# Reordering TensorE's steps inside a block of an attention kernel: both score pairs ahead of the weighted sum

## The chip, the cores and the metric

The kernel runs on one core of a Trainium2 chip. The metric is the device time in microseconds (us) of one execution; a kernel is run several times and the median is quoted. One further execution is profiled, and its trace is what the rows below come from.

## The reference

The reference normalises `x` (4 batches, 1024 positions, 128 channels), and adds two things to it: 16-head attention with head width 8 and a per-head bias that depends on the distance of positions, and a mixture of 8 experts with low-rank additions. The change touches the attention alone:

```python
xn = _layernorm(x, axis=-1)
qkv = xn @ W_qkv + b_qkv
scores = einsum('bhtd,bhsd->bhts', q, k) * scale + bias
w = softmax(scores, axis=-1)
y = einsum('bhts,bhsd->bhtd', w, v)
out = x + (y @ W_proj + b_proj) + ffn(xn)
```

## The kernel before, in words

A first phase (some 211 us) normalises, makes queries, keys and values and runs the experts. The second phase, where the change lies, does attention for 32 units one after the other; a unit `v` is a pair of heads of one batch. It is written by hand, one instruction stream for each engine, with semaphores between them; each engine works strictly in the order of its stream.

A unit has 8 blocks (`i`, `NT = 8`), one for each tile of 128 keys. In a block TensorE does four kinds of work:

- **Scores** (`scores`, L1145, matmuls on L1154): for each half `c` of the queries (512 of them) the scores of both heads, into a pair of PSUM banks. There are two pairs (banks 0 and 1, banks 2 and 3), used in turn; `items` (L1055) lists who uses them, and `wait_pair` (L1129) waits until the user two places earlier in that list is done. ScalarE takes the exponential of a pair (L1287, `n = 2 * i + c`, 128 x 1024) into one of 8 slots of `probs`; GpSimd then multiplies the diagonal tile by a factor (L1118).
- **Halves of the maximum** (`ring_halves`, L1160, matmuls on L405): scores of later units over 512 keys, four in a block, into three banks used in turn (`RING_BANKS`). VectorE reduces each to a maximum of a row (L442). A half may be written when the reduction three halves earlier is done (`ring_wait`, L445). These maxima are subtracted in the softmax, so they run one to two units ahead.
- **Weighted sum** (`weigh`, L1169, matmuls on L1182): the exponentials of two blocks ago (`LAG = 2`) times the values, in two parts of 256 queries, summed in bank 7 over three units.
- **Turns** (transposes). In block 2 (`Y_STEP`) of every third unit the finished sum of the last three units, which ScalarE has copied out of bank 7 (`copy_y`, L1264), is transposed (`turn_y`, L1193) and copied again (`copy_yt`, L1268). VectorE takes a reciprocal of it in block 5 (L1302). In block 6 (`MAX_STEP`) of every unit the maxima of the next unit are transposed (`turn_maxima`, L483) and copied by ScalarE to `m_rows` (`copy_maxima`, L492). Both turns use a score bank pair, so they stand in `items` too.

SyncE's queue (SP) then carries `m_rows` in two transfers into the next unit's staged queries (`stage_maxima`, L452). The first scores of that unit wait for both (`m_staged`, L1150). Behind these two, SP has the staging of the unit after (`stage`, L375), which waits for the last scores of the unit whose place it takes.

The streams are unrolled for the first 5 and the last 3 units; 8 rounds of a loop of three units lie between (`units`, L1071). In unit 30 from block 4 on, and in unit 31, no halves are left; in unit 31 TensorE also transposes and projects the finished heads (`turn_heads`, L1197, and `project`, L1210).

Before the change, the order in a block of TensorE's stream is: scores 0, weighted sum part 0, halves 0 and 1, turns, weighted sum part 1, scores 1, halves 2 and 3. ScalarE's stream has the copies for the turns between the block's two exponentials (L1277 to L1282).

Of the kernel before, what the change touches and what calls it, by code (L numbers as in the profile page):

```python
# [56 lines left out]
LAG = 2  # L57
# [29 lines left out]
def wait(eng, sem, value):  # L87

    if isinstance(value, int) and value <= 0:
        return  # L90
    eng.wait_ge(sem, value)
# [230 lines left out]
def number(t, v):  # L322
    return t * RING + v


def slot_of(v):
    return v % RING


def fill(t, v):  # L330

    return t + (v // RING + 1)
# [658 lines left out]
def phase2(nc, sem, psum, values, heads_out, ident, ident_b, k_stage, q_stage, v_stage, factor,  # L991
           acc, wp, out, steps):

    with ExitStack() as ph:
# [32 lines left out]
        Y_STEP, MAX_STEP = 2, 6  # L1027
# [3 lines left out]
        def beyond(t, v):  # L1031
            return isinstance(t, int) and v >= UNITS

        def final(t, v):
            return isinstance(t, int) and v == UNITS - 1

        def begins(v):
            return v % RING == 0

        def earlier(t, v):  # L1040

            return t + v // RING - 1

        def ring_count(t, v, part, n):

            return number(t, v) * (2 * RINGED) + (FIRST + part * RINGED + n)

        def ring_bank(v, part, n):
            return RING_BANKS[(v * 2 * RINGED + part * RINGED + n) % RING]

        def target(t, v, part):

            return None if beyond(t, v + 1 + part) else (t, v + 1 + part)

        def items(v):  # L1055

            row = []
            for i in range(NT):
                turns = []
                if i == Y_STEP and begins(v) and v:  # L1060
                    turns.append(("y", 0, 0))
                if i == MAX_STEP and v + 1 < UNITS:
                    turns.append(("m", 0, 0))
                row += [("s", i, 0)] + turns + [("s", i, 1)]
            return row

        def pair_of(v, item):

            return 2 * ((sum(len(items(w)) for w in range(v)) + items(v).index(item)) % 2)
# [22 lines left out]
        with nc.Block() as block:  # L1092
# [35 lines left out]
            def _(pe):  # L1128
                def wait_pair(t, v, item):  # L1129

                    u, row = number(t, v), items(v)
                    k = row.index(item) - 2
                    if k < 0:
                        if isinstance(t, int) and v == 0:
                            return
                        u, row = number(t, v - 1), items(v - 1)
                    kind, i, c = row[k]
                    if kind == "s":
                        pe.wait_ge(e_ready, u * TILE_STEPS + 2 * i + c + 1)
                    elif kind == "y":  # L1140
                        pe.wait_ge(yt_copied, earlier(t, v) + 1)
                    else:
                        pe.wait_ge(mt_copied, u + 2)

                def scores(t, v, i, c):  # L1145

                    slot = slot_of(v)
                    bank = pair_of(v, ("s", i, c))
                    if i == 0 and c == 0:
                        pe.wait_ge(m_staged[slot], fill(t, v) * 32)  # L1150
                    wait_pair(t, v, ("s", i, c))
                    for t0, t1, form, rows in regions_by_queries(i, c):
                        for a in range(2):
                            ins = nc.tensor.matmul(  # L1154
                                psum[:, bank + a, t0 - c * 512:t1 - c * 512],
                                k_stage[a * HB:a * HB + rows, slot, form, i * P:(i + 1) * P],
                                q_stage[a * HB:a * HB + rows, slot, t0:t1], start=True, stop=True)
                    ins.then_inc(s_ready, 1)

                def ring_halves(t, v, i, k):  # L1160

                    part = i // CT
                    n = SPREAD[i % CT][0] + k
                    if n < SPREAD[i % CT][1] and target(t, v, part):
                        j, h, a = RING_ORDER[n]
                        steps.ring_wait(pe, ring_count(t, v, part, n))
                        steps.max_half(pe, t, v + 1 + part, a, j + CT * (1 - part), h, ring_bank(v, part, n))
# [54 lines left out]
                def body(t, v):  # L1222
                    start = isinstance(t, int) and v == 0
                    for i in range(NT):
                        scores(t, v, i, 0)
                        if i >= LAG:
                            weigh(t, v, i - LAG, 0)
                        elif not start:
                            weigh(t, v - 1, NT + i - LAG, 0)
                        ring_halves(t, v, i, 0)  # L1230
                        ring_halves(t, v, i, 1)
                        if i == Y_STEP and begins(v) and v:
                            wait_pair(t, v, ("y", 0, 0))
                            turn_y(earlier(t, v), pair_of(v, ("y", 0, 0)))
                        if i == MAX_STEP and not beyond(t, v + 1):
                            wait_pair(t, v, ("m", 0, 0))
                            steps.turn_maxima(pe, t, v + 1, pair_of(v, ("m", 0, 0)))
                        if i >= LAG:
                            weigh(t, v, i - LAG, 1)
                        elif not start:  # L1240
                            weigh(t, v - 1, NT + i - LAG, 1)
                        scores(t, v, i, 1)
                        ring_halves(t, v, i, 2)
                        ring_halves(t, v, i, 3)
                        if final(t, v):
                            if 1 <= i <= EARLY:
                                project(i - 1)
                            if i < EARLY:
                                turn_heads(i)
# [10 lines left out]
            @block.scalar  # L1260
            def _(act):
                def copy_y(g, end):
                    act.wait_ge(pv_done, end * NT)
                    nc.scalar.activation(y_cols[:, :], y_ps, ACT.Copy).then_inc(y_copied, 1)  # L1264

                def copy_yt(g, bank):
                    act.wait_ge(yt_ready, g + 1)
                    nc.scalar.activation(  # L1268
                        y_turned[:, :, :, :],
                        psum[:, bank].rearrange("p (q g w) -> p g q w", q=CT, w=VP)[:, :, :, 0:RING * YW],  # L1270
                        ACT.Copy).then_inc(yt_copied, 1)

                def body(t, v):
                    u = number(t, v)
                    for i in range(NT):
                        for c in range(2):
                            if c == 1 and i == LAG - 1 and begins(v) and v:  # L1277
                                copy_y(earlier(t, v), u)
                            if c == 1 and i == Y_STEP and begins(v) and v:
                                copy_yt(earlier(t, v), pair_of(v, ("y", 0, 0)))  # L1280
                            if c == 1 and i == MAX_STEP and not beyond(t, v + 1):
                                steps.copy_maxima(act, t, v + 1, pair_of(v, ("m", 0, 0)))  # L1282
                            n = 2 * i + c
                            bank = pair_of(v, ("s", i, c))
                            act.wait_ge(s_ready, u * TILE_STEPS + n + 1)
                            wait(act, pv_done, u * NT + i + 1 - PROBS // 2)
                            nc.scalar.activation(  # L1287
                                probs[:, n % PROBS], psum[:, bank:bank + 2, :], ACT.Exp).then_inc(e_ready, 1)
                        if i == CT and begins(v - 1) and v > 1:
                            act.wait_ge(y_done, 2 * (earlier(t, v) + 1))  # L1290
                units(body, act)
                copy_y(LAST_GROUP, UNITS)
                copy_yt(LAST_GROUP, LAST_BANK)

                act.wait_ge(turn_ready, EARLY + 1)
                nc.scalar.activation(turned[:, EARLY % 2], psum[:, TURN_BANK[EARLY]], ACT.Copy).then_inc(turn_copied, 1)
# [59 lines left out]
def regions_by_queries(i, c):  # L1356

    lo, hi = c * 512, c * 512 + 512
    spans = ((0, i * P, 0, MAIN), (i * P, (i + 1) * P, 0, ALL), ((i + 1) * P, T, 1, ALL))
    return [(max(lo, t0), min(hi, t1), form, rows) for t0, t1, form, rows in spans if max(lo, t0) < min(hi, t1)]  # L1360
# [84 lines left out]
```

## Time and profile before

| | us |
|---|---|
| median of 3 runs | 865.19 (863.08 to 865.67) |
| the profiled execution's own time | 863.13 |
| its span, first to last instruction | 861.3 |
| TensorE matmuls busy in the span | 817.9 (95%) |
| VectorE busy | 754.4 (88%) |
| ScalarE busy | 615.9 (71%) |
| GpSimd busy | 329.0 (38%) |

A row of a timeline gives the start in us, the duration, the engine, the line of the kernel, the operation, what it writes and reads, its shape, and how many instructions are merged into the row; in brackets the idle time of the engine just before and what ended it. PE is TensorE's matmul, PEld its weight load, DVE is VectorE, ACT ScalarE, POOL GpSimd, SPq SyncE's queue. The durations of matmuls are modelled and overlap, so the start of the next kind of work tells more than an end. A row of a group gives busy us and the mean ns of one, then the idle time before them and its releaser.

### The profile page before, as it was taken

The numbers are of one execution on the slowest core, as the hardware profiler recorded it, in microseconds if no ns is written. First come the engines' busy times: TensorE is split into PE (matmuls) and PEld (weight loads), VectorE is DVE, ScalarE is ACT, GpSimd is POOL, SyncE is SP. The second block draws the span as 40 slices with busy tenths as digits, with TensorE's granted clock in tenths as the row PEclk, the third lists the DMA queues.
The fourth block names the chain that finished last, engine by engine and source line by source line (L and its number), as shares of the span: only waits on it lengthen the run. The fifth ranks groups of instructions, "written<-read, shape, count | busy, mean of one in ns | idle before, by whom it ended". The sixth has DMA issues, their size and how long they took to land.

```text
span 861.3 us, 24617 instructions
## 1 busy us (share of the span) xinstructions
PE 817.9 (95%) x8492; PEld 364.9 (42%) x8492; DVE 754.4 (88%) x1444; ACT 615.9 (71%) x808; POOL 329.0 (38%) x550
## 2 busy tenths in 40 slices
PE   3769999897999999999999999999999999999996
PEld 2345565444344434434444344334344343444454
DVE  5986666874999999999999999999999999999922
ACT  3655555233788888878878887887887887877873
POOL 2435565233333433434334334334333333333331
PEclk9989999998999999999999999999999999999999
DMA  5262332201211111111121111111111111111012
GB/s 173 86 182 63 96 93 73 74 1 31 50 41 41 42 41 41 41 40 40 44 55 51 45 39 39 39 39 39 39 39 40 45 51 56 43 39 40 2 39 62
DMA packets 42037, 46.02 MB, mean 53 GB/s; under 512 B 7516, under 2 KB 30812, under 8 KB 41992
## 3 DMA queue, kind: packets, MB, share of 16 engines
q1 hardware_dynamic: 41992, 45.43, 18.6%
q8 instruction: 27, 0.44, 0.2%
q14 instruction: 18, 0.15, 0.1%
HBM read 30.33 MB, written 14.68 MB: 52 GB/s over the span
## 4 chain that ended last, share of the span: by engine, by line
PE 73%; issue 1%; ACT 1%; DVE 1%; DMA 0%; POOLq 0%; POOL 0%; SPq 0%; ACTq 0%
PE psum L1182 33%; PE psum L405 20%; PE psum L1154 17%; PE psum L1218 1%; PE psum L1193 1%; PE psum L483 1%; PE psum L1205 1%; ACT probs L1287 0%; DVE negmax L442 0%; DMA q_stage<-m_rows 0%; POOLq L1092 0%; POOL probs L1118 0%; SPq L452 0%; DVE acc L1316 0%; ACT y_cols L1264 0%
## 5 line engine op out<-in xcount | busy, mean ns | idle before, releaser
L442 DVE TENSOR_REDUCE negmax<-psum 128x1 f32<-128x512 f32 x976 | 589.8, 682 | 7.6 <-PE psum L405 7.6
L1287 ACT ACTIVATE probs<-psum 128x1024 f32<-128x1024 f32 x512 | 497.5, 1022 | 131.0 <-PE psum L1154 131.0
L1118 POOL TENSOR_TENSOR probs<-probs,factor 128x256 f32<-128x256 f32 x256 | 187.0, 730 | 393.7 <-ACT probs L1287 393.6
L1182 PE MATMUL psum<-probs,v_stage 128*32 128x256 f32 x4096 | 325.4, 392 | 1.3 <-POOL probs L1118 0.9
L405 PE MATMUL psum<-k_stage,q_stage 63*128 63x128 bf16 (+7 forms) x1792 | 249.4, 290 | 4.3 <-DVE negmax L427 2.6
L1154 PE MATMUL psum<-q_stage,k_stage 63*128 63x128 bf16 (+7 forms) x1792 | 218.5, 288 | 4.3 <-PEq L590 1.7
L405 PEld LDWEIGHTS psum<-k_stage,q_stage 63*128 63x128 bf16 (+1 forms) x1792 | 111.7, 94 | 161.1 <-issue 86.6
L1182 PEld LDWEIGHTS psum<-probs,v_stage 128*32 128x32 f32 x4096 | 82.0, 108 | 117.8 <-issue 109.7
L1154 PEld LDWEIGHTS psum<-q_stage,k_stage 63*128 63x128 bf16 (+1 forms) x1792 | 81.1, 94 | 115.9 <-ACT probs L1287 88.5
L627 POOL TENSOR_TENSOR hid<-relu 128x512 f32<-128x512 f32 x32 | 41.4, 1310 | 76.0 <-ACT relu L805 75.5
L801 ACT ACTIVATE relu<-psum,bcol 128x512 f32<-128x512 f32 x32 | 21.7, 685 | 55.1 <-PE psum L707 55.1
L843 DVE TENSOR_TENSOR values<-psum,brow 128x128 f32<-128x128 f32 x32 | 9.1, 284 | 31.8 <-PE psum L677 31.7
L427 DVE TENSOR_REDUCE negmax<-psum 128x1 f32<-128x512 f32 x48 | 30.9, 686 | 6.7 <-PE psum L405 5.7
L705 PE MATMUL psum<-xnT,wi 128*128 128x512 f32 x64 | 33.4, 604 | 2.7 <-ACT maskedT L794 2.7
L714 PE MATMUL psum<-maskedT,wb 128*128 128x512 f32 x64 | 33.6, 625 | 1.5 <-ACT relu L801 1.5
L730 PE MATMUL psum<-wo,hid 128*128 128x128 f32 x256 | 34.2, 296 | 0.1
L730 PEld LDWEIGHTS psum<-wo,hid 128*128 128x128 f32 x256 | 33.6, 212 | 1.3 <-issue 0.7
L805 ACT ACTIVATE relu<-psum,bcol 128x512 f32<-128x512 f32 x32 | 22.0, 688 | 16.7 <-PE psum L714 16.7
L707 PE MATMUL psum<-maskedT,wb 128*128 128x512 f32 x64 | 33.4, 604 | 0.0
L677 PE MATMUL psum<-wx,xnT 128*128 128x264 f32 x64 | 17.4, 412 | 7.2 <-DVE xa L851 7.2
L607 POOL TENSOR_TENSOR acc<-acc,extra 128x512 f32<-128x512 f32 x8 | 12.2, 1521 | 16.5 <-ACT extra L782 16.4
L677 PEld LDWEIGHTS psum<-wx,xnT 128*128 128x128 f32 x64 | 12.0, 199 | 14.9 <-DVE xa L851 9.4
(96 smaller groups left out, 454.7 us busy)
## 6 DMA issues: line engine op xcount, KB each, us to landing
k_stage<-k_parts SPq DMA_DIRECT2D x64, 192.0 KB
q_parts<-parts SPq DMA_DIRECT2D x48, 128.0 KB, 2.3
k_parts<-parts SPq DMA_DIRECT2D x48, 128.0 KB, 2.3
q_stage<-q_parts SPq DMA_DIRECT2D x64, 96.0 KB
factor<-in_factors SPq DMA_DIRECT2D x32, 128.0 KB, 2.5
k_stage<-in_k_rows SPq DMA_DIRECT2D x64, 48.0 KB
out<-acc SPq DMA_DIRECT2D x8, 256.0 KB, 2.3
q_stage<-in_const_rows SPq DMA_DIRECT2D x64, 6.0 KB
```

What stands on the lines that cost most here:

```text
L405: ins = nc.tensor.matmul(psum[:, bank, s0 - h * 512:s1 - h * 512], q_stage[a * HB:a * HB + rows, slot, j * P:(j + 1) * P], k_stage[a * HB: ...
L427: nc.vector.tensor_reduce(negmax[:, v, j, a, h:h + 1], psum[:, HALF_BANKS[n % 2], :], AX_X, ALU.max, negate=True).then_inc(half_used, 1)
L442: nc.vector.tensor_reduce(negmax[:, slot_of(v), j, a, h:h + 1], psum[:, bank, :], AX_X, ALU.max, negate=True).then_inc(half_used, 1)
L627: nc.gpsimd.tensor_tensor(hid[:, f], relu[:, f % 2, 0], relu[:, f % 2, 1], ALU.add).then_inc(hid_ready, 1)
L705: nc.tensor.matmul(psum[:, 6 + f % 2, :], wi[:, fs], xnT[:, par], start=True, stop=False)
L707: nc.tensor.matmul(psum[:, 6 + f % 2, :], wb[:, fs], maskedT[:, 0], start=False, stop=True).then_inc(in_ready, 1)
L714: nc.tensor.matmul(psum[:, 6 + f % 2, :], wb[:, fs], maskedT[:, 1], start=False, stop=True, skip_group_check=True).then_inc(in_ready, 1)
L730: last = nc.tensor.matmul(psum[:, Y_BANK, n * P:(n + 1) * P], hid[:, f, n * P:(n + 1) * P], wo[:, f], start=(f == 0), stop=(f == NF - 1))
L1118: nc.gpsimd.tensor_tensor(tile, tile, factor[:, slot], ALU.mult).then_inc(d_ready, 1)
L1154: ins = nc.tensor.matmul(psum[:, bank + a, t0 - c * 512:t1 - c * 512], k_stage[a * HB:a * HB + rows, slot, form, i * P:(i + 1) * P], q_sta ...
L1182: ins = nc.tensor.matmul(y_ps[g:g + VP, cols], v_stage[:, slot, i, a, :], probs[:, (2 * i + c) % PROBS, a, cols], start=(i == 0 and begins ...
L1287: nc.scalar.activation(probs[:, n % PROBS], psum[:, bank:bank + 2, :], ACT.Exp).then_inc(e_ready, 1)
```

## The change

TensorE's order in a block becomes: scores 0, halves 0 and 1, scores 1, weighted sum part 0, turns, halves 2 and 3, weighted sum part 1. The list of users of the bank pairs puts the turns behind both score pairs of their block. ScalarE's copies follow: the copy of the weighted sum moves from ahead of the second exponential of block 1 to ahead of the first of block 2; the two other copies move from ahead of the second exponential of their block to behind it.

```diff
@@ items
-                row += [("s", i, 0)] + turns + [("s", i, 1)]
+                row += [("s", i, 0), ("s", i, 1)] + turns
@@ tensor: body
                         scores(t, v, i, 0)
+                        ring_halves(t, v, i, 0)
+                        ring_halves(t, v, i, 1)
+                        scores(t, v, i, 1)
                         if i >= LAG:
                             weigh(t, v, i - LAG, 0)
                         elif not start:
                             weigh(t, v - 1, NT + i - LAG, 0)
-                        ring_halves(t, v, i, 0)
-                        ring_halves(t, v, i, 1)
                         if i == Y_STEP and begins(v) and v:
                             wait_pair(t, v, ("y", 0, 0))
                             turn_y(earlier(t, v), pair_of(v, ("y", 0, 0)))
                         if i == MAX_STEP and not beyond(t, v + 1):
                             wait_pair(t, v, ("m", 0, 0))
                             steps.turn_maxima(pe, t, v + 1, pair_of(v, ("m", 0, 0)))
+                        ring_halves(t, v, i, 2)
+                        ring_halves(t, v, i, 3)
                         if i >= LAG:
                             weigh(t, v, i - LAG, 1)
                         elif not start:
                             weigh(t, v - 1, NT + i - LAG, 1)
-                        scores(t, v, i, 1)
-                        ring_halves(t, v, i, 2)
-                        ring_halves(t, v, i, 3)
@@ scalar: body
                         for c in range(2):
-                            if c == 1 and i == LAG - 1 and begins(v) and v:
+                            if c == 0 and i == LAG and begins(v) and v:
                                 copy_y(earlier(t, v), u)
-                            if c == 1 and i == Y_STEP and begins(v) and v:
-                                copy_yt(earlier(t, v), pair_of(v, ("y", 0, 0)))
-                            if c == 1 and i == MAX_STEP and not beyond(t, v + 1):
-                                steps.copy_maxima(act, t, v + 1, pair_of(v, ("m", 0, 0)))
                             n = 2 * i + c
                             ...
                             nc.scalar.activation(
                                 probs[:, n % PROBS], psum[:, bank:bank + 2, :], ACT.Exp).then_inc(e_ready, 1)
+                        if i == Y_STEP and begins(v) and v:
+                            copy_yt(earlier(t, v), pair_of(v, ("y", 0, 0)))
+                        if i == MAX_STEP and not beyond(t, v + 1):
+                            steps.copy_maxima(act, t, v + 1, pair_of(v, ("m", 0, 0)))
```

## Rows read from the trace of the kernel before

**Rows 1.** Busy us by stretch: PE, PEld, DVE, ACT, POOL (instructions), granted clock, DMA.

```profile
500.00:600.00 100.00, 99.52 (x1226) 40.48 (x1218) 98.34 (x169) 80.61 (x90) 37.75 (x75) 1.00 0.15 42
```

**Rows 2.** Groups of VectorE from 225 to 817 us.

```profile
L442 DVE TENSOR_REDUCE negmax<-psum 128x1 f32<-128x512 f32 x956 | 577.6, 682 | 5.4 <-PE psum L405 5.4
...
L1302 DVE RECIPROCAL y_inv<-y_turned 128x48 f32<-128x48 f32 x9 | 4.0, 445 | 0.0
```

**Rows 3.** Timeline, a block without turns.

```profile
475.21 3.68 DVE L442 TENSOR_REDUCE negmax<-psum 128x1 f32<-128x512 f32 x6
475.64 0.39 PE L1154 MATMUL psum<-q_stage,k_stage 63*128 63x512 bf16 x2
475.87 0.42 PE L405 MATMUL psum<-k_stage,q_stage 63*128 63x256 bf16 x5
...
476.07 1.94 ACT L1287 ACTIVATE probs<-psum 128x1024 f32<-128x1024 f32 x2 [0.45 <-PE psum L1154]
...
476.49 0.64 PE L1182 MATMUL psum<-probs,v_stage 128*32 128x256 f32 x8
...
477.07 0.47 PE L405 MATMUL psum<-k_stage,q_stage 63*128 63x512 bf16 x2
...
478.04 0.39 PE L1154 MATMUL psum<-q_stage,k_stage 63*128 63x512 bf16 x2
```

**Rows 4.** Timeline, block 6 (the maxima's turn) to the loop's jump back.

```profile
483.60 1.94 ACT L1287 ACTIVATE probs<-psum 128x1024 f32<-128x1024 f32 x2 [0.79 <-PE psum L1154]
...
484.57 0.48 PE L405 MATMUL psum<-k_stage,q_stage 63*128 63x256 bf16 x6
...
485.43 0.26 ACT L492 ACTIVATE m_rows<-psum 48x128 bf16<-48x128 bf16 x1
...
485.95 0.38 PE L405 MATMUL psum<-k_stage,q_stage 51*128 51x512 bf16 x2
...
488.24 0.46 PE L405 MATMUL psum<-k_stage,q_stage 51*128 51x512 bf16 x2
...
488.90 0.40 PE L1154 MATMUL psum<-q_stage,k_stage 63*128 63x128 bf16 x4 [0.20 <-issue]
...
489.80 0.39 PE L405 MATMUL psum<-k_stage,q_stage 63*128 63x512 bf16 x2
```

**Rows 5.** Timeline, last boundary of units: copy of the maxima, scores that waited.

```profile
821.68 0.26 ACT L492 ACTIVATE m_rows<-psum 48x128 bf16<-48x128 bf16 x1
...
824.69 0.39 PE L1154 MATMUL psum<-q_stage,k_stage 63*128 63x128 bf16 x4 [0.73 <-DMA q_stage<-m_rows]
```

**Rows 6.** Timeline, blocks 1 and 2 with the weighted sum's turn.

```profile
452.39 0.64 PE L1182 MATMUL psum<-probs,v_stage 128*32 128x256 f32 x8
...
453.09 0.60 ACT L1264 ACTIVATE y_cols<-psum 128x512 f32<-128x512 f32 x1 [0.15 <-PE psum L1182]
453.19 0.48 PE L405 MATMUL psum<-k_stage,q_stage 63*128 63x128 bf16 x6
...
453.59 1.94 ACT L1287 ACTIVATE probs<-psum 128x1024 f32<-128x1024 f32 x2
...
454.50 0.39 PE L405 MATMUL psum<-k_stage,q_stage 63*128 63x512 bf16 x2
...
454.82 0.66 PE L1193 MATMUL psum<-ident,y_cols 128*128 128x128 f32 x4
...
455.41 0.64 PE L1182 MATMUL psum<-probs,v_stage 128*32 128x256 f32 x8
...
456.20 0.39 PE L405 MATMUL psum<-k_stage,q_stage 63*128 63x256 bf16 x6
...
456.62 0.69 DVE L442 TENSOR_REDUCE negmax<-psum 128x1 f32<-128x512 f32 x1 [0.41 <-PE psum L405]
```

**Rows 7.** Timeline, the last two exponentials.

```profile
845.97 1.02 ACT L1287 ACTIVATE probs<-psum 128x1024 f32<-128x1024 f32 x1 [0.39 <-PE psum L1154]
...
847.30 1.02 ACT L1287 ACTIVATE probs<-psum 128x1024 f32<-128x1024 f32 x1 [0.30 <-PE psum L1154]
```

## The prediction

> **What bounds the kernel now.** I read the busy time by stretch first, since the phases have different limits. In a stretch of the main loop [rows 1] TensorE's row is 99.5% busy and VectorE's 98.3%, ScalarE's 81%. TensorE's share holds modelled and overlapping matmuls, so the two are told apart by who waits. VectorE's groups [rows 2] show 956 reductions of a half of the maximum with only 5.4 us of idle time before them: it hardly waits for anyone. The timeline of an undisturbed block [rows 3] gives the rhythm: six reductions in 3.68 us, the last one 0.68 long, so one starts every 0.60 us; a block has four, and the block's first score pair recurs after 2.40 us (475.64 to 478.04). So VectorE sets the pace, with TensorE close behind. How close: the halves at 475.87 can be reduced 0.42 later (456.20 to 456.62, where VectorE did wait [rows 6]), at 476.29; VectorE comes to them two reductions after 475.21, at 476.41. TensorE is 0.12 us ahead, no more, because only three banks hold halves. The rule for all that follows: **from one pair of halves to the next TensorE may take 1.20 + 0.12 = 1.32 us; what goes beyond is lost.**
>
> Two places exceed this today. At the loop's jump back, pair to pair is 1.56 (488.24 to 489.80 [rows 4]), with 0.66 from halves to scores where 0.22 is usual: 0.24 lost, 7 times, 1.7 us. The maxima's turn stretches a gap to 1.38 (484.57 to 485.95 [rows 4]): 0.06 in each of 21 units (in the 9 others VectorE's reciprocal covers it), 1.3 us. The turn of the weighted sum takes two gaps to 3.01 (453.19 to 456.20 [rows 6]) where 2.40 is due.
>
> **The change, part by part.** No matmul, exponential, reduction or transfer is added or removed. In a plain block the sequence scores, halves, scores, weighted, halves, weighted has the same six steps between pairs of halves: 0.62 from halves over scores to weighted sum (475.87 to 476.49) and 0.58 on to halves (477.07) [rows 3], 1.20 together as before. Cost nothing, VectorE being the cover. The second score pair comes about 0.6 earlier in its block, behind the exponential of the same half one block ago. First score pair to exponential 0.43, second exponential 0.92 later (1.94 less 1.02 [rows 3]), 1.02 long: done at 2.37 of the block, wanted at 2.40 + 0.45. Cover 0.48 us; without it each block would pay up to its excess over 0.12. The first part of the weighted sum comes later, so GpSimd's factor has more time; the slot of the exponentials is freed half a block later but still a block before it is wanted. SP's list keeps its order: the next unit's staging stands behind the two transfers of the maxima, whose landing is what is late next.
>
> *The maxima's turn (block 6 of each unit).* Its copy on ScalarE moves from between the two exponentials to behind both. Counted from the first score pair of block 6: exponential at 0.43, second at +0.92, copy +0.91 behind that one's start (484.52 to 485.43 [rows 4]), the copy 0.26, and from its end to the first scores of the next unit 2.75, where those waited for this transfer (821.94 to 824.69 [rows 5]). Sum **5.27 us**. The schedule wants these scores after two blocks, 4.80. They are 0.47 late, 0.35 beyond the slack. The bubble of the loop's jump (0.44 = 0.66 - 0.22) runs beside this wait, not behind it. In units with a reciprocal VectorE itself is about 0.36 later there (445 ns [rows 2] less the 0.08 by which neighbours overlap), 4.80 + 0.36 + 0.12 covers 5.27, and nothing is lost. Boundaries that halves follow: 30, of which 9 have the reciprocal: 21 x 0.35 = 7.4 us. The 1.7 and 1.3 us of today lie inside the same stretch and go: **+4.4 us**. The unknown here is whether the transfer lands as fast with the staging issued close behind, and whether bubble and wait overlap. Bounds: no loss (0) and all of 0.47 plus the bubble, 21 x 0.47 + 7 x 0.44 = 13.0 us. I take 7.4, since row 824.69 has the wait itself.
>
> *The weighted sum's turn (block 2 of 10 units with halves).* Its copy follows the last weighted part by 0.70 (452.39 to 453.09), and an exponential 0.50 later (453.59 [rows 6]). The last part now ends the block, 0.58 ahead of the next scores: copy at 0.12 of block 2, its first exponential at 0.62, done at 1.64. The turn now takes that exponential's banks and waits for it; TensorE would be there at 0.23 + 0.62 + 0.58 = 1.43. From the turn to the next step 0.59 (454.82 to 455.41): halves at 2.23, the pair before at 0.23, a gap of 2.00. The gap ahead of it is normal again, 1.20 (today 1.31, with a wait for the copy). Two gaps 3.20 against 3.01: 0.19 x 10 = **+1.9 us**. Bounds: 0 if the copy ends early enough, 0.30 x 10 = 3.0 with the earlier gap unchanged.
>
> *The end, without halves.* The last unit's first scores come one exponential later (the copy at 821.68 moves behind it): +0.92. The last exponential no longer waits behind a weighted sum: 847.30 follows 845.97 by 1.33 [rows 7] and can follow by 0.92: -0.41. **+0.5 us.** Next to this stand the moves between scores and weighted sum: scores to halves took 0.23, halves over scores to weighted 0.62, so scores to weighted some 0.40 [rows 3]. The Trainium skill, "TensorEngine Tiling (Array Packing)", Key Properties, says that a change of tiling mode drains TensorE. By that rule plain blocks keep their four changes, and the six last blocks with projections lose one each; at 0.17 a change (0.40 - 0.23) the sum would be 1.0 us less.
>
> **Sum:** 4.4 + 1.9 + 0.5 = 6.8 us on the profiled execution's own 863.13 (span 861.3 and 1.8 around it), 869.9. The runs' median lies 2.1 above that execution, so I go half of the way, 1.1: **871.0 us**. By the bounds: 863.1 - 3.0 + 0 - 0.4 = 859.7, and 863.1 + 10.0 + 3.0 + 0.9 + 2.1 = 879.1.
>
> **The rivals.** *No change.* TensorE runs further ahead of VectorE than 0.12, and the 0.47 falls into it. For: three banks could hold 1.8 us of halves. Against: the 0.24 lost at 488.24, where a bubble of only 0.44 came through. Then today's 3.0 go, 1.9 and 0.5 come: 862.5, with the offset 863.6. The Trainium skill's page "Perfetto Trace Analysis", Identifying the Most-Contended Engine, tells to work on the engine of highest occupancy and not to judge TensorE by matmul busy time. By it a new order on TensorE, with VectorE at 98%, leaves the time as it is; the waits of rows 2 agree that VectorE is that engine.
>
> *Faster, by cover.* The second part of the weighted sum, 0.58 of work that waits for nothing, now stands between the last halves of a unit and the next unit's scores. If the copy's transfer landed 2.40 us or less after the copy (5.27 - 2.75 + 2.40 = 4.92), the bubble and the maxima's turn would cost nothing: -3.0. Were the exponential done by 1.43 as well, the weighted sum's turn would take 1.20 + 1.79 = 2.99 where it takes 3.01: -0.2. With -0.4 from the last exponential -3.6: 859.5, with the offset 860.6. It decides at 2.40; the row says 2.75.
>
> *Slower still.* The bubble comes behind the wait, and the slack is gone at a unit's end: 13.0 in place of 7.4, 875.5, with the offset 876.6.
>
> **The numbers.** A measurement here tells about 0.3% (2.6 us) from no change. Forecast 0.66; slower still 0.10; no change 0.14; cover 0.10. So slower 0.76, same 0.14, faster 0.10. The range reaches from the middle of no change to past slower still: 864 to 880.
>
> **What would show it.** In the profile after: the copy of the maxima directly behind the second exponential of block 6; the first scores of a unit behind the transfer, some 5.3 us after those of block 6 in units without a reciprocal; reductions that then idle for about 0.35; the weighted sum's turn behind an exponential. VectorE's idle time before reductions would go up by several us. Wrong if no wait for the maxima's transfer stands at the unit boundaries, if reductions there stay 0.60 apart, or if second score pairs begin to wait for exponentials in every block.

## The result, and the profile after

The changed kernel takes 878.03 us (median of 4 runs, 875.24 to 879.40), the kernel before 864.28 (4 runs beside them): a ratio of 1.0157, with a 95% interval of 1.0128 to 1.0186. The way is the one forecast; the size is not: 13.75 us more by the medians, where 5.8 were forecast against the median of 865.19.

Busy time in the same stretch as [rows 1], of the changed kernel (columns as there):

```profile
500.00:600.00 100.00, 97.03 (x1199) 39.85 (x1191) 96.61 (x165) 78.52 (x88) 37.22 (x74) 1.00 0.14 39
```

VectorE's group of reductions from 225 to 833 us, as in [rows 2]:

```profile
L442 DVE TENSOR_REDUCE negmax<-psum 128x1 f32<-128x512 f32 x962 | 584.0, 682 | 16.2 <-PE psum L405 15.2
```

The chain that ended last, by line, of the kernel before and of the changed one:

```profile
PE psum L1182 33%; PE psum L405 20%; PE psum L1154 17%; PE psum L1218 1%; PE psum L1193 1%; PE psum L483 1%; PE psum L1205 1%; ACT probs L1287 0%; DVE negmax L442 0%; DMA q_stage<-m_rows 0%; POOLq L1092 0%; POOL probs L1118 0%; SPq L452 0%; DVE acc L1316 0%; ACT y_cols L1264 0%
PE psum L1182 24%; PE psum L405 15%; PE psum L1154 13%; DMA q_stage<-m_rows 7%; ACT probs L1283 4%; SPq L452 3%; ACT m_rows L492 1%; PE psum L1218 1%; PE psum L1193 1%; PE psum L1205 1%; DVE negmax L442 0%; ACTq L91 0%; ACTq L488 0%; ACTq L1281 0%; POOLq L1092 0%
```

VectorE is busy for 96.6% where it was 98.3%, and its idle time before reductions has gone from 5.4 to 16.2 us. The transfer of the maxima and its issue (L452), at 0% in the chain before, have grown in it: with the copy (L492) they take 11% of the span. Followed in order of time, from block 6 of a plain unit to the next unit's first scores (start, us, what; the chain of the changed kernel):

```profile
451.65 0.34 PE psum L1154 x2
451.99 0.02 issue
452.01 0.04 ACTq L91
452.04 0.04 issue
452.09 0.05 ACT probs L1283
...
453.01 0.53 ACT probs L1283
...
453.91 0.27 ACT m_rows L492
454.18 0.02 issue
454.20 0.76 SPq L452
454.96 0.05 issue
455.01 1.92 DMA q_stage<-m_rows
456.94 0.12 issue
457.06 0.39 PE psum L1154 x4
```

These are the links of the prediction's sum: scores, exponential, second exponential, copy, two issues, landing, scores. Their lengths can be read off together with the timeline of the same stretch:

```profile
451.58 0.39 PE L1154 MATMUL psum<-q_stage,k_stage 51*128 51x512 bf16 x2
451.81 0.42 PE L405 MATMUL psum<-k_stage,q_stage 63*128 63x256 bf16 x5
...
453.24 0.23 PE L483 MATMUL psum<-ident_b,m_pad 128*128 128x128 bf16 x1 [0.17 <-ACT probs L1283]
...
453.40 0.45 PE L405 MATMUL psum<-k_stage,q_stage 51*128 51x512 bf16 x2
...
453.82 3.68 DVE L442 TENSOR_REDUCE negmax<-psum 128x1 f32<-128x512 f32 x6 [0.20 <-PE psum L405]
...
457.06 0.39 PE L1154 MATMUL psum<-q_stage,k_stage 63*128 63x128 bf16 x4 [0.33 <-DMA q_stage<-m_rows]
...
457.70 0.69 DVE L442 TENSOR_REDUCE negmax<-psum 128x1 f32<-128x512 f32 x1 [0.19 <-PE psum L405]
```

From block 6's first scores (451.58) to the next unit's (457.06) are 5.48 us where 5.27 were forecast. The excess is in two places: the exponential starts 0.51 behind its scores, not 0.43, with a register operation (ACTq L91) just ahead of it; and the scores go 0.12 behind the landing, 2.89 behind the copy's end (454.17), not 2.75. At a boundary ahead of the loop, where the waits are on constants, the same distance is 5.28, as forecast:

```profile
249.69 0.39 PE L1154 MATMUL psum<-q_stage,k_stage 51*128 51x512 bf16 x2
...
254.97 0.39 PE L1154 MATMUL psum<-q_stage,k_stage 63*128 63x128 bf16 x4 [0.28 <-DMA q_stage<-m_rows]
```

The weighted sum's turn, against [rows 6] (timeline of the changed kernel):

```profile
461.87 0.60 ACT L1264 ACTIVATE y_cols<-psum 128x512 f32<-128x512 f32 x1
461.97 0.45 PE L405 MATMUL psum<-k_stage,q_stage 63*128 63x512 bf16 x2
...
462.36 1.94 ACT L1283 ACTIVATE probs<-psum 128x1024 f32<-128x1024 f32 x2
...
463.43 0.66 PE L1193 MATMUL psum<-ident,y_cols 128*128 128x128 f32 x4
...
464.02 0.40 PE L405 MATMUL psum<-k_stage,q_stage 63*128 63x256 bf16 x6
...
464.45 2.48 DVE L442 TENSOR_REDUCE negmax<-psum 128x1 f32<-128x512 f32 x4 [0.68 <-PE psum L405]
```

The copy pushes the exponential to 462.36, the turn waits for that exponential's end at 463.38, and the halves come 2.05 us after those before them (2.00 forecast).

The two profiled executions differ by more than the change costs: 878.96 against 863.13. Some 3.5 us of it lie ahead of unit 1 (its first exponential at 235.66 against 232.11), where the granted clock differs. Busy time in the stretch just ahead, the kernel before, then the changed one (the clock, a mean of its two levels, is the last column but two):

```profile
221.00:232.00 11.00, 11.00 (x139) 4.23 (x136) 10.96 (x20) 8.71 (x10) 3.97 (x9) 1.00 0.01 3
```

```profile
221.00:232.00 11.00, 10.98 (x125) 3.97 (x121) 9.76 (x17) 7.43 (x8) 3.24 (x9) 0.86 0.01 1
```

From that exponential to the end of the span the changed kernel takes 641.5 us, the kernel before 629.2: 12.3 more, and this is what the change has to account for. In the other traces unit 1 starts anywhere between 228.71 and 235.57, whatever the order, so I compare kernels by **three units of the loop**: the time between the sixth and the thirtieth copy of the maxima in the trace, 24 units, divided by 8. The kernel before has 476.86 / 8 = 59.61 us, the changed one 487.56 / 8 = 60.94.

### The profile page after: what moved, and what is told of

Read it like the earlier page. It is cut to its first block, busy times and chain, and to the rows that moved or that the text cites. A ratio compares the mean times of both kernels' runs of the same rounds, so it can differ in the third digit from the quotient of the medians.

```text
span 877.2 us, 24617 instructions
## 1 busy us (share of the span) xinstructions
PE 822.7 (94%) x8492; PEld 368.2 (42%) x8492; DVE 756.1 (86%) x1444; ACT 613.7 (70%) x808; POOL 327.2 (37%) x550
## 4 chain that ended last, share of the span: by engine, by line
PE 54%; DMA 7%; issue 6%; ACT 5%; SPq 3%; DVE 1%; ACTq 0%; POOLq 0%; POOL 0%
PE psum L1182 24%; PE psum L405 15%; PE psum L1154 13%; DMA q_stage<-m_rows 7%; ACT probs L1283 4%; SPq L452 3%; ACT m_rows L492 1%; PE psum L1218 1%; PE psum L1193 1%; PE psum L1205 1%; DVE negmax L442 0%; ACTq L91 0%; ACTq L488 0%; ACTq L1281 0%; POOLq L1092 0%
## 5 line engine op out<-in xcount | busy, mean ns | idle before, releaser
L405 PE MATMUL psum<-k_stage,q_stage 63*128 63x128 bf16 (+7 forms) x1792 | 246.9, 290 | 4.3 <-DVE negmax L427 2.6
L1154 PE MATMUL psum<-q_stage,k_stage 63*128 63x128 bf16 (+7 forms) x1792 | 213.4, 288 | 13.2 <-DMA q_stage<-m_rows 10.7
L714 PE MATMUL psum<-maskedT,wb 128*128 128x512 f32 x64 | 35.2, 647 | 0.0
L707 PE MATMUL psum<-maskedT,wb 128*128 128x512 f32 x64 | 34.2, 616 | 0.0
L714 PEld LDWEIGHTS psum<-maskedT,wb 128*128 128x128 f32 x64 | 10.9, 196 | 16.6 <-ACT relu L801 9.7
```

What stands on the lines that cost most here:

```text
L405: ins = nc.tensor.matmul(psum[:, bank, s0 - h * 512:s1 - h * 512], q_stage[a * HB:a * HB + rows, slot, j * P:(j + 1) * P], k_stage[a * HB: ...
L707: nc.tensor.matmul(psum[:, 6 + f % 2, :], wb[:, fs], maskedT[:, 0], start=False, stop=True).then_inc(in_ready, 1)
L714: nc.tensor.matmul(psum[:, 6 + f % 2, :], wb[:, fs], maskedT[:, 1], start=False, stop=True, skip_group_check=True).then_inc(in_ready, 1)
L1154: ins = nc.tensor.matmul(psum[:, bank + a, t0 - c * 512:t1 - c * 512], k_stage[a * HB:a * HB + rows, slot, form, i * P:(i + 1) * P], q_sta ...
```

## The experiments

Theory A is the prediction's: the first scores of a unit wait for a transfer whose copy now stands behind the second exponential. Theory B: the new order itself costs in every block. All kernels below do the whole computation.

| kernel | median us | ratio to before (95%) | three units, us |
|---|---|---|---|
| before | 864.28 | 1 | 59.61 |
| changed | 878.03 | 1.0157 (1.0128 to 1.0186) | 60.94 |
| maxima a block earlier | 871.40 | 1.0109 (1.0082 to 1.0136) | 60.37 |
| ScalarE's waits turned round | 873.67 | 1.0148 (1.0121 to 1.0174) | 60.70 |
| turns behind halves 2 and 3 | 874.73 | 1.0152 (1.0122 to 1.0182) | 60.81 |
| old order, maxima late | 903.27 (one execution) | | 63.40 |
| both waits turned round | 873.29 | 1.0114 (1.0076 to 1.0152) | 60.53 |
| transfer over two queues | 867.92 | 1.0043 (1.0019 to 1.0066) | 60.07 |
| new order, early maxima, late turns | 862.16 | 0.9979 (0.9957 to 1.0001) | 59.36 |
| the same, TensorE's waits turned too | 861.99 | 0.9980 (0.9961 to 1.0000) | 59.35 |

The ratios go by runs of the kernel before on the same chip, whose medians there were 862.30 (rows 3 to 6 of the table) and 863.52 (the last four).

**Old order, maxima late.** One part of the change alone, on the kernel before:

```diff
@@ items
-                row += [("s", i, 0)] + turns + [("s", i, 1)]
+                row += [("s", i, 0)] + turns + [("s", i, 1)] + late
@@ tensor: body
                         scores(t, v, i, 1)
+                        if i == MAX_STEP and not beyond(t, v + 1):
+                            wait_pair(t, v, ("m", 0, 0))
+                            steps.turn_maxima(pe, t, v + 1, pair_of(v, ("m", 0, 0)))
```

Only the lines that come in are shown for TensorE; the same three go from ahead of the weighted sum's second part. `late` holds the maxima's turn, which `turns` no longer does; ScalarE's copy of the maxima stands behind the second exponential, as in the change.

> The kernel before with one part of the change alone: the maxima's turn of block 6 stands behind the second score pair and its copy behind the second exponential; TensorE's order is otherwise the old one. Theory A: counted from block 6's first scores, second scores at 1.94 us, their exponential at 2.38, copy at 3.29 to 3.55, first scores of the next unit at 6.44 (2.89 behind the copy, as in the changed kernel), where 4.78 + 0.12 would cost nothing: 1.54 in 21 plain units, 1.18 in 9 with the reciprocal, less today's 3.0: about 40 us more than before, 904 us. Theory B (it is the order of scores, halves and weighted sum that costs, not the lateness of the maxima): 863 to 867 us.

It took 903.27 us. Its timeline, from block 6's first scores to the next unit's:

```profile
460.12 0.45 PE L1154 MATMUL psum<-q_stage,k_stage 51*128 51x512 bf16 x2
...
462.06 0.40 PE L1154 MATMUL psum<-q_stage,k_stage 51*128 51x256 bf16 x6
...
462.49 1.02 ACT L1285 ACTIVATE probs<-psum 128x1024 f32<-128x1024 f32 x1 [0.45 <-PE psum L1154]
...
463.41 0.26 ACT L492 ACTIVATE m_rows<-psum 48x128 bf16<-48x128 bf16 x1
...
466.59 0.39 PE L1154 MATMUL psum<-q_stage,k_stage 63*128 63x128 bf16 x4 [0.56 <-DMA q_stage<-m_rows]
```

Second scores at 1.94, their exponential at 2.37, the copy at 3.29, the next unit's scores at 6.47: theory A link by link. The lateness of the maxima alone, with the old order of everything else, costs three times what the whole change does, since there the second exponential comes later. So the lateness is enough for a loss without the new order; whether the order adds to it is for the last two kernels to tell.

**Maxima a block earlier.** On the changed kernel:

```diff
-        Y_STEP, MAX_STEP = 2, 6
+        Y_STEP, MAX_STEP = 2, 5
@@ gpsimd: body
-                        if i == NT // 2 and not beyond(t, v + 1):
+                        if i == NT // 2 - 1 and not beyond(t, v + 1):
                             steps.part_maxima(pool, t, v + 1)
```

> The changed kernel with the maxima's turn, copy and transfer one block earlier (block 5; GpSimd splits the maxima in block 3 instead of 4), its place inside the block as in the changed kernel. Theory A (the first scores of a unit wait for a transfer whose copy now stands behind the second exponential): the copy comes 2.4 us earlier, the scores no longer wait, reductions at plain unit boundaries are 0.60 apart again (at the loop's jump perhaps 0.85). The turn's own gap of 0.29 stays and now shows in units with a reciprocal too. Time: 878.0 - 21 x 0.28 - 9 x 0.25 + 9 x 0.29 + up to 7 x 0.25 = 872.4 to 874.2 us. Theory B (the new order itself costs in every block, through drains or exponentials that come late): the unit length of 20.06 us stays, 878 us.

Three units take 60.37, 0.57 less than the changed kernel; 2 x 0.28 + 0.25 - 0.29 = 0.52 was expected. The boundary in its timeline:

```profile
442.81 0.26 ACT L492 ACTIVATE m_rows<-psum 48x128 bf16<-48x128 bf16 x1
...
447.95 0.39 PE L1154 MATMUL psum<-q_stage,k_stage 63*128 63x128 bf16 x4
448.18 0.46 PE L405 MATMUL psum<-k_stage,q_stage 63*128 63x512 bf16 x2
```

No wait stands before the scores at 447.95, the copy being 5.1 us old. What is left over the kernel before is the gap at the turns: in this trace VectorE's reductions wait 0.20 at each turn of the maxima and 0.68 at that of the weighted sum, and nowhere else in the loop.

**Transfer over two queues.** On the changed kernel, the second transfer issued by ScalarE behind its copy:

```diff
@@ stage_maxima
-        for a in range(2):
+        for a in range(1):
             sp.dma_start(q_stage[most(a), slot, :], m_rows[a * MX * NT:(a + 1) * MX * NT, :]).then_inc(m_staged[slot], 16)
+    def stage_second(act, t, v):
+        u, slot = number(t, v), slot_of(v)
+        wait(act, mt_copied, u + 1)
+        act.dma_start(q_stage[most(1), slot, :], m_rows[MX * NT:2 * MX * NT, :]).then_inc(m_staged[slot], 16)
...
```

> The changed kernel with the second of the two transfers of the maxima issued from ScalarE's queue right behind the copy, beside the first one on SyncE's, where it stood 0.80 us behind it. Theory A: both land some 2.0 us behind the copy, the first scores of a unit could go at 4.7 us and are no longer held; the turn's own gap of 0.29 stays. Plain units 19.77 instead of 20.06 us, units with the reciprocal 20.55 instead of 20.80: 21 x 0.29 + 9 x 0.25 = 8.3 us less than the changed kernel. ScalarE's issue (some 0.7 us) ends about when its next exponential's scores are there, cost 0 to 0.1 a unit. Theory B (order itself): 20.06 stays.

Three units 60.07: 0.87 less than the changed kernel, and 2 x 0.29 + 0.25 = 0.83 was expected. Its timeline, the two issues side by side and the scores without a wait:

```profile
451.49 0.77 SPq L452 DMA_DIRECT2D q_stage<-m_rows  x1
451.50 0.73 ACTq L457 DMA_DIRECT2D q_stage<-m_rows  x1
...
453.95 0.39 PE L1161 MATMUL psum<-q_stage,k_stage 63*128 63x128 bf16 x4
```

The row at 453.95 is a unit's first scores, 2.48 behind the copy's end (451.47). Nothing but the issue of one of the two transfers was touched here, so the boundary's loss is the transfer's. VectorE's only waits before reductions that are left in the loop are those at the turns, 0.20 and 0.68.

**ScalarE's waits turned round, then both.** On the changed kernel:

```diff
@@ scalar: body
-                            act.wait_ge(s_ready, u * TILE_STEPS + n + 1)
                             wait(act, pv_done, u * NT + i + 1 - PROBS // 2)
+                            act.wait_ge(s_ready, u * TILE_STEPS + n + 1)
@@ scores (second kernel alone)
-                    if i == 0 and c == 0:
-                        pe.wait_ge(m_staged[slot], fill(t, v) * 32)
                     wait_pair(t, v, ("s", i, c))
+                    if i == 0 and c == 0:
+                        pe.wait_ge(m_staged[slot], fill(t, v) * 32)
```

> The changed kernel with the two waits ahead of ScalarE's exponential in the other order: first for the slot of the exponentials, then for the scores. In the changed kernel's loop the first exponential of a block starts 0.51 us after its scores, outside the loop 0.43, and a register operation of the second wait stands between. Theory A with this as part of the missing size: 0.43 in the loop too, the first scores of a unit 5.41 instead of 5.49 us after those of block 6, 0.08 us less in each of 30 units: 878.0 - 2.4 = 875.6 us, plain units 19.98 instead of 20.06 us. If the 0.08 comes from elsewhere (the matmuls' end): 0.51 stays, 878 us.

> The changed kernel with both orders of waits turned round: ScalarE waits for the slot of the exponentials first and for the scores second (alone this gave 5.41 instead of 5.49 us from block 6's first scores to the next unit's), and TensorE waits for the score banks first and for the maxima's transfer second, at the first scores of a unit. In the changed kernel's trace the last landing at 456.94 is followed by a register operation at 456.96 and the scores at 457.06. Theory A: another 0.08 us goes, 5.33; plain units 19.91 instead of 19.99 (20.06 in the changed kernel). In time 30 x 0.16 = 4.8 us less than the changed kernel. If the register operation is not on the path: 5.41 and 19.99 stay.

Timeline of the first kernel:

```profile
447.35 0.39 PE L1154 MATMUL psum<-q_stage,k_stage 51*128 51x512 bf16 x2
...
447.78 1.94 ACT L1283 ACTIVATE probs<-psum 128x1024 f32<-128x1024 f32 x2 [0.45 <-PE psum L1154]
...
452.78 0.39 PE L1154 MATMUL psum<-q_stage,k_stage 63*128 63x128 bf16 x4 [0.36 <-DMA q_stage<-m_rows]
```

and of the second:

```profile
447.35 0.39 PE L1154 MATMUL psum<-q_stage,k_stage 51*128 51x512 bf16 x2
...
452.68 0.39 PE L1154 MATMUL psum<-q_stage,k_stage 63*128 63x128 bf16 x4 [0.23 <-DMA q_stage<-m_rows]
```

Scores to exponential is 0.43 again, and block 6 to the next unit 5.43, then 5.33, where the changed kernel has 5.48. Three units go 60.94, 60.70, 60.53: 0.24 and 0.17, close to three times 0.08 and a little under it. So two register operations, each behind one wait and ahead of another, make up some 0.16 of the 0.21 that the forecast chain lacked. Outside the loop, with waits on constants, turning ScalarE's waits round does the opposite: scores to exponential takes 0.49 where the changed kernel has 0.43. In time the first step is inside the interval of the changed kernel; the unit lengths show it, the medians do not.

**Turns behind halves 2 and 3.** On the changed kernel, the lines of the two turns moved below `ring_halves(t, v, i, 3)`:

```diff
-                        if i == Y_STEP and begins(v) and v:
...
                         ring_halves(t, v, i, 2)
                         ring_halves(t, v, i, 3)
+                        if i == Y_STEP and begins(v) and v:
+                            wait_pair(t, v, ("y", 0, 0))
+                            turn_y(earlier(t, v), pair_of(v, ("y", 0, 0)))
+                        if i == MAX_STEP and not beyond(t, v + 1):
...
```

> The changed kernel with both turns moved on TensorE behind halves 2 and 3 of their block, ahead of the weighted sum's second part. Theory A: the maxima's copy waits for the second exponential anyway, so the distance from block 6's first scores to the next unit's stays 5.49 us and plain units stay at 20.06 us, though the gap at the turn itself (0.29) falls below 0.1 and that at the boundary grows by as much. The weighted sum's turn no longer waits for its exponential: the reduction behind it is late by 0.40 instead of 0.77, 10 x 0.37 = 3.7 us, so 874.3 us. Theory C (the turn's wait for an exponential is itself what costs in plain units): the 0.29 goes without coming back, 21 x 0.23 = 4.8 us more, 869.5 us. Theory B: 878 us.

In a plain unit:

```profile
446.45 0.47 PE L405 MATMUL psum<-k_stage,q_stage 51*128 51x512 bf16 x2
446.85 0.23 PE L483 MATMUL psum<-ident_b,m_pad 128*128 128x128 bf16 x1
...
450.49 0.40 PE L1154 MATMUL psum<-q_stage,k_stage 63*128 63x128 bf16 x4 [0.56 <-DMA q_stage<-m_rows]
...
451.13 0.69 DVE L442 TENSOR_REDUCE negmax<-psum 128x1 f32<-128x512 f32 x1 [0.42 <-PE psum L405]
```

The turn waits for nothing now, and the boundary has taken over its loss: VectorE waits 0.42 at 451.13 where it waited 0.19 at 457.70 in the changed kernel. The copies in a plain unit stay 20.06 apart. Theory C falls: within this chain, time saved at the turn is not time saved. The other half of the expectation missed: three units went down by 0.13 only, where the weighted sum's turn was to give 0.37. The traces show most of it: VectorE's wait behind that turn fell from 0.68 to 0.42, 0.26 and not 0.37, and at the boundary of the unit with the reciprocal its wait rose from 0.16 to 0.24.

**New order, early maxima, late turns.** The moves of the first and the last experiment together, and ScalarE's waits turned round.

> The changed kernel's order of scores, halves and weighted sum, without its late maxima: turn and copy a block earlier (block 5), both turns behind halves 2 and 3, ScalarE's waits in the other order. Theory A: neither the boundary nor the maxima's turn costs; plain units 19.47 to 19.55 us, units with the weighted sum's turn 20.3 to 20.4 (0.36 for the reciprocal, 0.50 at that turn). Three units 59.3 to 59.5 us, where the kernel before has 59.63: the same as before or up to 3 us faster. Theory B (the order itself costs): slower than before by several us, three units 60 us or more.

> As the kernel with the early, late turns, and TensorE's two waits at a unit's first scores turned round as well. Theory A: nothing waits for the transfer any more, so this changes nothing but a register operation of 0.08 us at a point with 0.12 to spare: the same unit lengths within 0.05 us, the same time.

Three units 59.36 and 59.35 against 59.61 of the kernel before: with the maxima in time, the new order costs nothing and is 0.25 shorter. Theory B falls with that. The 0.25 is about what the kernel before loses behind the loop's jump back, where VectorE waits 0.19 once in three units; in these two it waits at the weighted sum's turn alone. The old order with early maxima and late turns was not run. VectorE's reductions of the first of the two, from 225 to 822 us:

```profile
L442 DVE TENSOR_REDUCE negmax<-psum 128x1 f32<-128x512 f32 x962 | 580.6, 688 | 4.6 <-PE psum L405 4.6
```

Its idle time, 4.6 us, is below the 5.4 of [rows 2]. The ratios, 0.998 with intervals that reach 1.000, are some 2 us and not clear of no change. TensorE's waits turned round added nothing, as expected where no transfer is waited for.

## Why the prediction was right or wrong

**What bounds the kernel: right.** VectorE sets the pace and TensorE has some 0.12 to spare. The late-maxima kernel tests the rule at a size of 1.5 us a unit: 904 was expected, and its one execution took 903.3; in the changed kernel halves 1.59 apart (451.81 to 453.40) are 0.27 over the 1.32.

**Plain blocks cost nothing: right.** The new order with early maxima is not longer than the old.

**The maxima's turn: the mechanism right, the term too small.** The step that failed is "Sum **5.27 us**", and with it "0.35 beyond the slack" and "nothing is lost" in units with a reciprocal. The sum was 5.48, so the loss is 5.48 - 4.80 - 0.12 = 0.56 in a plain unit and 5.48 - 5.28 = 0.20 with a reciprocal. VectorE's own waits bear the size out: in a plain unit 0.20 behind the turn and 0.19 behind the boundary (453.82, 457.70), each with the 0.08 by which neighbours otherwise overlap, make 0.55. Over the 24 units of the loop 0.21 more each is 5.0 us, most of what lay between forecast and result. Two numbers came from rows that could not show it. The 0.43 from scores to exponential was read where the register operation of the wait ran unseen, behind the exponential ahead, and the 2.75 from the copy to the scores at a boundary outside the loop [rows 5], where the waits are on constants and the two issues took 1.44 us, not 1.53. That the bubble of the jump back runs beside the wait was right: a plain boundary with the jump is as long as the one shown without it (scores at 492.43 and 497.92, 5.49 apart, against 5.48), and VectorE waits some 0.2 behind either.

**The weighted sum's turn: right, a little small.** 2.05 for a gap of 2.00; VectorE waited 0.68 there where it waited 0.41, 0.27 x 10 = 2.7 us against 1.9 forecast.

**The end: the two terms right, one left out of the sum.** The last unit's first scores follow block 6's first exponential by 4.81 where it was 3.91, 0.90 later, and the last two exponentials follow each other in 0.92 (1.94 less 1.02, against 1.33 in [rows 7]). The blocks with projections are shorter too. Their exponentials before, and in the changed kernel:

```profile
833.71 1.02 ACT L1287 ACTIVATE probs<-psum 128x1024 f32<-128x1024 f32 x1 [0.83 <-PE psum L1154]
...
836.88 1.02 ACT L1287 ACTIVATE probs<-psum 128x1024 f32<-128x1024 f32 x1 [0.82 <-PE psum L1154]
```

```profile
853.42 1.94 ACT L1283 ACTIVATE probs<-psum 128x1024 f32<-128x1024 f32 x2 [1.13 <-PE psum L1154]
...
859.56 1.94 ACT L1283 ACTIVATE probs<-psum 128x1024 f32<-128x1024 f32 x2 [1.08 <-PE psum L1154]
```

A block takes 3.07 (half of 859.56 - 853.42); the kernel before took 3.17. Six blocks make 0.6 us less. From VectorE's last reduction to the end of the span the traces differ by 0.1 us (44.3 before, 44.4), where the forecast had 0.5. The prediction's estimate for this, 1.0 us, starts from the Trainium skill, "TensorEngine Tiling (Array Packing)", Key Properties, by which a change of tiling mode drains TensorE. The traces agree in sign, but no run separates a drain from other causes.

**Together.** 6.8 forecast, 5.0 for the chain, 0.8 for the weighted sum's turn and 0.4 less at the end make 12.2 us; the traces differ by 12.3 from unit 1 on. The medians differ by 13.75; the rest lies ahead of unit 1 or in the spread of the runs, and no run shows which.

**The rivals.** "No change" fell: TensorE does not run further ahead, and the late scores reach VectorE. "Cover" needed a landing 2.40 behind the copy; it was 2.89. "Slower still" had the size nearest to the result (876.6), but not for its reason. The Trainium skill's page "Perfetto Trace Analysis", Identifying the Most-Contended Engine, tells to optimize the engine of highest occupancy first and not to judge TensorE by matmul busy time; the trace agrees that VectorE is that engine, at 98.3% before and 96.6% after. What failed is the inference that an order on another engine leaves the time alone: VectorE lost 1.7 points of occupancy, since the order decides when its input arrives.

## What to carry to other kernels

When a step moves behind another on one engine, follow what it feeds to the last consumer, transfers included, and add the links up against the time that the schedule allows: here a copy moved by one exponential reached a transfer that had only tenths of a microsecond to spare. Take each link's length from a row inside the loop in which it really is waited for; rows outside a loop, or rows that other work hides, leave out small costs that then recur in every round. An order that loses by a late transfer can be sound: give the transfer an earlier start or a queue of its own before giving up the order.

## What the runs showed that I had not expected

- A wait on a register's value costs its register operation (0.04 us in the chain) and some 0.08 us in all when it stands behind another wait that ends last: 0.51 against 0.43 from scores to exponential, 0.12 against 0.05 from landing to scores (456.94 to 457.06; 452.63 to 452.68 in the chain of the kernel with both waits turned round). In the loop it is hidden with the two waits in the other order; outside the loop that order cost 0.06 on ScalarE (0.49 against 0.43). In the kernel before it was hidden on ScalarE because the operation ran during the exponential ahead of it.
- The second of two small transfers on one queue is issued some 0.8 us behind the first (1.53 for both, 0.77 and 0.73 alone). With the second on ScalarE's queue both start together, and the unit lengths were those expected without any cost of ScalarE's issue, though the exponential behind it starts 0.77 behind its scores where the changed kernel has 0.51.
